# Two buffers instead of three, two small weights moved, and another order of the last tile at the joint of two matrix products

## What was changed

The block buffer of tile t is XB[t % 2] for every tile (before, tile 14 used XB[1] and tile 15 the home of X[0]). BBT moves from the home of XB[1] to that of X[0], and AGW (home: XB[0]) and BBT are fetched after tile 1's xn rows and after tile 14's stores; bias and the first two x1 rows are fetched after all stores. The last tile's quarters go in the order 1, 0, 2, 3, so that xn rows of tile 0 are fetched after its first quarter, and the last two chunks of W after its second. The first two `feed`s leave chunks 14 and 15 for a second pass, and the first `head` comes after all four.

```diff
@@ -105,6 +105,10 @@
     return 1 if s < 2 else s
 
 
+def quarters(t):
+    return [1, 0, 2, 3] if t == 15 else [0, 1, 2, 3]
+
+
 def ybank(t, nn):
     return 2 * ((2 * t + nn // 2) % 4) + nn % 2
 
@@ -165,7 +169,7 @@
     STG = [VH[:, 12 * 2048:13 * 2048], VH[:, 13 * 2048:14 * 2048]]
 
     AGW = WK[:, 28672:30848]
-    BBT = WK[:, 30848:32896]
+    BBT = WK[:, 32896:34944]
     X = [WK[:, 32896:34944], WK[:, 34944:36992]]
     XN = WK[:, 36992:39040]
     XNF = WKF[:, 18496:19520]
@@ -183,11 +187,17 @@
         return 0 if t == 15 else 7 if t == 14 else t // 2
 
     def xpairs(t):
-        n = [14336, 15424, 16448][xb_index(t)]
+        n = [14336, 15424][t % 2]
         return WKF[:, n:n + 1024]
 
+    def xb_index(t):
+        return t % 2
+
+    def xb_uses(t):
+        return t // 2
+
     def xblocks(t):
-        return (XB + [X[0]])[xb_index(t)]
+        return XB[t % 2]
 
     def xn_rows(t):
         return X1R[2] if t == 0 else VH[:, t * 2048:(t + 1) * 2048]
@@ -251,7 +261,7 @@
     d_agw, d_bbt, d_bias = sem("d_agw"), sem("d_bbt"), sem("d_bias")
     d_x1s = [sem("d_x1s%d" % i) for i in range(2)]
     d_x1r = [sem("d_x1r%d" % i) for i in range(3)]
-    d_xns = [sem("d_xns%d" % i) for i in range(3)]
+    d_xns = [sem("d_xns%d" % i) for i in range(2)]
     d_xn = [sem("d_xn%d" % i) for i in range(NT)]
     d_out = [sem("d_out%d" % i) for i in range(3)]
     d_fin = [sem("d_fin%d" % i) for i in range(4)]
@@ -351,25 +361,25 @@
             if t < 15:
                 e.dma_start(wchunk(t - 1, 0, 2048),
                             wt_d.ap()[(t - 1) * 128:t * 128, :]).then_inc(d_w[t - 1], 16)
-            if t == 14:
-                e.wait_ge(d_xns[0], 64 * 7)
-                e.dma_start(AGW, agw_d.ap()).then_inc(d_agw, 16)
             if t == 15:
-                e.wait_ge(multiplied, 4 * 15 + 1)
+                e.wait_ge(multiplied, 4 * 15 + 2)
                 for c in (14, 15):
                     e.dma_start(wchunk(c, 0, 2048),
                                 wt_d.ap()[c * 128:(c + 1) * 128, :]).then_inc(d_w[c], 16)
-                e.wait_ge(multiplied, 64)
-                load_xn(1)
-                e.wait_ge(d_xns[1], 64 * 8)
-                e.dma_start(BBT, bbt_d.ap()).then_inc(d_bbt, 16)
-                for u in range(2, NT):
-                    load_xn(u)
             if t + 1 < NT:
                 u = t + 1
                 e.wait_ge(d_x1s[u % 2], 16 * (u // 2))
                 e.wait_ge(xn_made, u - 1)
                 e.dma_start(X[u % 2], x_d.ap()[u * 128:(u + 1) * 128, :]).then_inc(d_x[u % 2], 16)
+        e.wait_ge(multiplied, 64)
+        load_xn(1)
+        e.wait_ge(d_x1s[0], 16 * 8)
+        e.wait_ge(xn_made, 15)
+        e.dma_start(BBT, bbt_d.ap()).then_inc(d_bbt, 16)
+        e.wait_ge(d_xns[0], 64 * 8)
+        e.dma_start(AGW, agw_d.ap()).then_inc(d_agw, 16)
+        for t in range(2, NT):
+            load_xn(t)
 
     def sync_program(e):
         e.dma_start(PHIT[:, :], phit_d.ap()).then_inc(d_phit, 16)
@@ -410,15 +420,13 @@
             e.dma_start(X1R[t % 3], x1s_d.ap()[t * 128:(t + 1) * 128, :]).then_inc(d_x1r[t % 3], 16)
 
         for t in range(NT):
-            if t == 15:
-                e.wait_ge(multiplied, 4 * 15 + 1)
-                e.dma_start(BIAS, bias_d.ap()).then_inc(d_bias, 16)
-                e.wait_ge(multiplied, 4 * 15 + 2)
-                for k in range(2):
-                    load_x1(k)
             e.wait_ge(x1_half, 2 * t + 2)
             e.dma_start(x1s_d.ap()[t * 128:(t + 1) * 128, :], X[t % 2]).then_inc(d_x1s[t % 2], 16)
             store_xn(t)
+
+        e.dma_start(BIAS, bias_d.ap()).then_inc(d_bias, 16)
+        for k in range(2):
+            load_x1(k)
 
         e.wait_ge(headed, 1)
         e.wait_ge(fed, 4)
@@ -557,7 +565,7 @@
             e.drain()
             e.activation(RS, LV, AF.Exp, scale=-0.5).then_inc(rstd_y, 1)
             if t == 14:
-                e.wait_ge(multiplied, 4 * 15 + 2)
+                e.wait_ge(multiplied, 4 * 15 + 1)
                 e.wait_ge(d_xns[0], 64)
                 e.dma_start(xn_rows(0), xns_d.ap()[0]).then_inc(d_xn[0], 16)
             e.wait_ge(var_x, t + 1)
@@ -728,8 +736,8 @@
 
         for t in range(NT):
             x = X[t % 2]
-            for nn in range(4):
-                e.wait_ge(multiplied, 4 * t + nn + 1)
+            for k, nn in enumerate(quarters(t)):
+                e.wait_ge(multiplied, 4 * t + k + 1)
                 e.bn_stats(ST[:, 6 * nn:6 * nn + 6], bank(ybank(t, nn)))
             e.drain()
             e.bn_aggr(MV, ST).then_inc(var_y, 1)
@@ -751,9 +759,7 @@
             e.bn_aggr(MV3, ST3).then_inc(var_x, 1)
             e.wait_ge(rstd_x, t + 1)
             e.tensor_scalar(XN, x, MV3[:, 0:1], RS3, ALU.subtract, ALU.mult).then_inc(xn_made, 1)
-            if t == 15:
-                e.wait_ge(d_x1s[0], 16 * 8)
-            elif t >= 2:
+            if t >= 2:
                 e.wait_ge(d_xns[xb_index(t)], 64 * xb_uses(t))
             e.drain()
             e.transpose(xpairs(t), XNF).then_inc(turned_x, 1)
@@ -999,9 +1005,9 @@
         for nn in range(1, 4):
             multiply(0, nn, [14, 15])
         for t in range(1, NT):
-            for nn in range(4):
+            for k, nn in enumerate(quarters(t)):
                 u = 2 * t + nn // 2
-                if u >= 4 and nn % 2 == 0:
+                if u >= 4 and k % 2 == 0:
                     e.wait_ge(x1_half, u - 3)
                 if t == 1 and nn == 0:
                     multiply(1, 0, [14, 15])
@@ -1030,16 +1036,16 @@
                 e.wait_ge(turned_out, t)
             e.transpose(PSB[:, 7 * 1024:7 * 1024 + 128], XAS[t % 2], IDENT[:, :]).then_inc(turned, 1)
 
-        def feed(t, nn):
+        def feed(t, nn, lo=0, hi=NCH):
             u = 2 * t + nn // 2
             if nn == 0:
                 e.wait_ge(d_xn[t], 16)
-            if nn % 2 == 0:
+            if nn % 2 == 0 and lo == 0:
                 if u < 3:
                     e.wait_ge(x1_half, 29 + u)
                 else:
                     e.wait_ge(added, u - 2)
-            for c in range(NCH):
+            for c in range(lo, hi):
                 if t == 0 and nn == 0:
                     e.wait_ge(d_w[c], 16)
                 e.matmul(bank(fbank(t, nn)), xn(t, c),
@@ -1053,11 +1059,13 @@
             e.matmul(bank(fbank(t, nn)), XAST[t % 2], BBT[:, nn * 512:(nn + 1) * 512],
                      start=False, stop=True).then_inc(fed, 1)
 
-        feed(0, 0)
-        feed(0, 1)
-        head(0)
+        feed(0, 0, 0, 14)
+        feed(0, 1, 0, 14)
+        feed(0, 0, 14, 16)
+        feed(0, 1, 14, 16)
         feed(0, 2)
         feed(0, 3)
+        head(0)
         feed(1, 0)
         turn(0)
         feed(1, 1)
```

## The computation

```python
def attn(x, W_q, W_kv, W_o):                       # per head of 128 columns
    q, kv = x @ W_q.T, x @ W_kv.T
    qf, kvf = l2norm(fft(q)), l2norm(fft(kv))
    return ifft(qf * cumsum(kvf, axis=1)).real @ W_o.T
def ffn(x, W, b, lora_A, lora_B, gate_w, gate_b):
    logits = x @ gate_w.T + gate_b
    gates, idx = softmax(top2(logits))
    delta = einsum("ner,eor->neo", einsum("nd,erd->ner", x, lora_A), lora_B)
    return x @ W.T + b + sum(delta[idx] * gates)
x = x + layernorm(attn(layernorm(x), ...))
x = x + layernorm(ffn(layernorm(x), ...))
```

## Baseline

| | |
|---|---|
| time, median of 3 runs | 1024.08 us (1022.4 to 1025.05) |
| the profiled execution | 1024.25 us; span of its slowest core (core 0) 1022.7 us |
| spans of cores 0 to 7 | 1022.7, 1021.9, 1014.7, 1020.5, 1018.1, 1017.1, 1015.9, 1017.7 us |
| TensorE, VectorE, ScalarE, GpSimd busy | 96%, 60%, 33%, 7% of the span |
| chain that ended last | TensorE 89%, DMA 4%, VectorE 2% and its queue 2% |
| TensorE's idle time, 700 to 800 us | 4.2 us for VectorE (line 745), 4.0 for the DMA of xn rows, 2.6 for VectorE (line 777) |
| DMA engines busy, 735 to 750 and 765 to 800 us | 0.88 to 1.09 of the stretch |

### One profiled run, no edit

The page is one execution under the profiler, slowest core; times in us unless marked ns, Lnnn a source line. Parts: engine busy times, 40 slices in busy tenths (PEclk is TensorE's granted clock), DMA queues, the critical chain, the costliest instruction groups (busy, mean ns, idle before and its releaser), DMA issues.

```text
span 1022.7 us, 14718 instructions; the slowest of 8 cores (1014.7 to 1022.7 us)
## 1 busy us (share of the span) xinstructions
PE 986.7 (96%) x5172; PEld 479.5 (47%) x5272; DVE 609.7 (60%) x866; ACT 340.1 (33%) x569; POOL 67.8 (7%) x129
## 2 busy tenths in 40 slices
PE   7989999999999999999999999999969899999996
PEld 7444444444444444444444444444434444444442
DVE  2144755554555546565467888788745756557565
ACT  5245766667666655555320000000000000000001
POOL 7000000000000000000001000000120000000000
PEclk9999999999999999999999999999989999999998
DMA  9995554665546312220276898889989633232222
GB/s 132 160 169 101 91 96 84 114 114 90 93 87 113 74 21 42 43 42 1 83 247 114 155 166 158 159 163 156 145 190 293 218 124 109 78 124 90 97 103 83
DMA packets 102408, 120.67 MB, mean 118 GB/s; under 512 B 70848, under 2 KB 79040, under 8 KB 99776
## 3 DMA queue, kind: packets, MB, share of 16 engines
q0 software_dynamic: 18000, 59.29, 35.8%
q1 hardware_dynamic: 84192, 59.91, 20.2%
q10 hardware_dynamic: 144, 0.52, 0.2%
HBM read 129.18 MB, written 41.94 MB: 167 GB/s over the span
## 4 chain that ended last, share of the span: by engine, by line
PE 89%; DMA 4%; DVE 2%; DVEq 2%; issue 1%; ACT 1%; POOL 0%; SPq 0%; ACTq 0%; POOLq 0%
PE PS L878 43%; PE PS L1045 20%; PE PS L975 19%; PE PS L857 2%; DMA xns<-WK 2%; DMA XT<-xt 2%; PE PS L869 1%; PE PS L1021 1%; PE PS L1053 1%; PE PS L914 1%; DVEq L792 0%; DVE WK L745 0%; DVE SM L733 0%; DVEq L747 0%; POOL WK L308 0%
## 5 line engine op out<-in xcount | busy, mean ns | idle before, releaser
L878 PE MATMUL PS<-XT,WK 128*128 128x512 bf16 x1999 | 476.6, 380 | 5.1 <-DMA XT<-xt 2.4
L878 PEld LDWEIGHTS PS<-XT,WK 128*128 128x128 bf16 x2048 | 196.1, 98 | 220.0 <-issue 5.1
L975 PE MATMUL PS<-XT,VH 128*128 128x512 bf16 x1004 | 220.3, 379 | 1.1
L1045 PE MATMUL PS<-WK,VH 128*128 128x512 bf16 x824 | 189.8, 381 | 1.2 <-issue 0.2
L975 PEld LDWEIGHTS PS<-XT,VH 128*128 128x128 bf16 x1024 | 100.2, 98 | 120.8
L621 DVE TENSOR_TENSOR WK<-WK 128x1024 bf16<-128x1024 bf16 x60 | 41.5, 692 | 152.2 <-ACT WK L473 152.2
L1045 PEld LDWEIGHTS PS<-WK,VH 128*128 128x128 bf16 x840 | 81.3, 98 | 95.1 <-issue 2.5
L454 ACT ACTIVATE WK<-PS 128x512 bf16<-128x512 f32 x116 | 68.0, 592 | 59.5 <-PE PS L857 57.4
L473 ACT ACTIVATE WK<-PS 128x1024 bf16<-128x1024 f32 x60 | 61.5, 1025 | 34.4 <-PE PS L878 31.9
L790 DVE TENSOR_TENSOR XT<-PS,XT 128x1024 f32<-128x1024 f32 x31 | 37.9, 1224 | 58.4 <-PE PS L1053 58.4
L478 ACT ACTIVATE WK<-PS 128x512 f32<-128x512 f32 x64 | 38.3, 599 | 77.7 <-PE PS L914 72.2
(11 more groups left out here) (92 smaller groups left out, 685.5 us busy)
## 6 DMA issues: line engine op xcount, KB each, us to landing
out<-XT SPq DMA_DIRECT2D x15, 1024.0 KB, 5.1
WK<-wkv POOLq DMA_DIRECT2D x16, 512.0 KB, 6.5
WK<-wq POOLq DMA_DIRECT2D x16, 512.0 KB, 6.6
WK<-wot POOLq DMA_DIRECT2D x16, 512.0 KB, 8.6
wos<-VH SPq DMA_DIRECT2D x32, 256.0 KB, 8.8
XT<-wos SPq DMA_DIRECT2D x4, 2048.0 KB, 9.0
WK<-x POOLq DMA_DIRECT2D x16, 512.0 KB, 7.9
x1s<-WK SPq DMA_DIRECT2D x16, 512.0 KB, 7.1
```

Source lines behind the costliest of these rows:

```text
L878: op = e.matmul(bank(2 * (i % 2) + r), WF[s % 3][:, c * 256 + r * 128:c * 256 + (r + 1) * 128], XT[:, b * 8192 + c * 512:b * 8192 + (c + 1 ...
L975: op = e.matmul(bank(bk), VH[:, c * 2048 + t * 128:c * 2048 + (t + 1) * 128], XT[:, nn * 8192 + c * 512:nn * 8192 + (c + 1) * 512], start= ...
L1045: e.matmul(bank(fbank(t, nn)), xn(t, c), wchunk(c, nn * 512, (nn + 1) * 512), start=(c == 0), stop=False)
```

## Measured

New time over old: 1.0137, so slower.

The changed kernel took 1038.70 us (median; 1023.97 before): a ratio of 1.0137, 95% interval 1.0112 to 1.0161, so it is slower by 14.7 us. The spans of the eight cores run from 1031.3 to 1037.2 us; the slowest is core 5. In some executions the cores of a die are granted a lower clock and the time is longer (one of the changed kernel's four, 1210.28 us); the times of the experiments are medians without these (with them, 1025.81 instead of 1024.04 us for the kernel with the block loads held, and 1022.63 and 1023.49 instead of 1021.79 and 1022.28 us for the kernel before, timed beside them).

A forecast was written before the change was run, and what follows sets the result against it. TensorE was taken to set the end, held up at the joint between the two big matrix products. Added 9 us (AGW 4.5 and 1.5, bias 3) less 10.9 gave about -2 us: 1022 us, range 1014 to 1031.

The forecast's parts named there:

- What comes off: At the joint of the two products, most of TensorE's waits for first-tile rows and tile 15, with slow restarts: 10.9 us off.
- AGW's wait: TensorE waits for AGW, fetched behind tile 14's block stores and landing about 765: 4.5 us, plus 1.5 for the restart.
- The term that was mis-sized: Tile 14's block stores, ahead of AGW's fetch: estimated to start near 748 and land near 757.
- The bias: Bias and residual rows stand behind tile 15's block stores, which start earlier, ahead of most loads: 3 us delay to first `add_bias`.
- The way to slower that was named: Tile 15's stores crawl amid block loads, bias ten us late, TensorE stands, plus full AGW wait: near 1031 us; slower 0.34.

## Review

### Why the prediction was wrong

The main cause of the slower time: the change puts fetches that the second product wants at once behind block stores. The bias and the first two x1 rows wait for tile 15's stores on SyncE's queue, AGW for the landing of tile 14's. With bias and x1 rows fetched ahead of tile 15's stores, AGW fetched without waiting for tile 14's, and the rest of the change kept, the kernel took 1013.88 us instead of 1038.70: these places cost 24.8 us (23.1 when each kernel is set against the kernel before that was timed beside it). The rest of the change gives some 8 to 10 us (1013.88 against 1022.28 us; ratio 0.9903, interval 0.9869 to 0.9938).

- What comes off (forecast: 10.9 us). Right in mechanism and nearly in size: after the change the feeds start without a wait and `head` no longer waits for tile 15, and with the late fetches put forward the kernel is 8 to 10 us faster than before. The 10.9 us were read from core 0, which set the time but whose two waits, 8.2 us together, were the longest of all; on the other cores they came to 4.3 to 6.6. How much of it belongs to the order of the quarters, the buffers or the split feeds was not tried.
- AGW's wait (forecast: 4.5 us and 1.5 of restart). The mechanism was right, the size too small: 8.4 us on the slowest core, and 2.7 us of slow matmuls. The term that was mis-sized is the duration given to tile 14's stores, 9 us. It was taken from a stretch where they needed 6.5 us from first issue to landing and the DMA engines had gaps (0.64 busy from 755 to 760 us). They started even earlier than estimated, at 744.7 instead of 748, but among other traffic (DMA engines 0.98 to 1.13 busy from 745 to 755 us) needed 14.7 us, and AGW itself 9.5 instead of 7.6.
- The bias (forecast: 3 us of delay). This is the step that failed and turned the sign. It rested on the sentence that tile 15's stores now start "ahead of most loads". They did start ahead, but by 1.4 us only: at 758.5 on core 5 (765.1 before), with the block loads at 759.9 (758.3 before), all 13 issued within 7.3 us. With the loads held away the stores still need 7.3 us to land, so a lead of 1.4 us does not take them past the crowd. The bias landed at 795.1; TensorE waited 14.7 us and lost 2.7 more in restarting. With the block loads held until the bias was there, the stores landed after 7.3 instead of 19.7 us, that wait was gone, and the kernel took 1024.04 us. So it is the meeting of the two that made the bias late, and that is shown.
- The x1 rows got no price of their own; in the changed kernel the bias hides them. With only the bias put forward the kernel took 1033.18 us: VectorE then waited for x1 rows. With bias and AGW forward it took 1033.57 us, VectorE waiting 18.3 us for x1 rows. With bias and x1 rows forward it fell to 1028.98 us, and with AGW too to 1013.88.
- The way to slower that was named is the one that happened, but its end, 1031 us, was too low, and the range ended there: it took ten us for the bias where the waits and restarts came to 17.4, and AGW's part was undersized beside it.
- The parts don't add up one by one. AGW put forward alone brings 6.0 us (1032.73 us), since TensorE then stands longer at the bias; put forward after bias and x1 rows it brings 15.1. Nearly a whole wait can hide behind another.

### What to carry to other kernels

When a fetch is moved behind a store in a queue, ask what else uses the DMA engines at the moment when that store will now run, and take its duration from such a moment, not from a quiet one. A store of many small pieces beside a flood of large loads can land nearly three times as late; that is free as long as nothing that is soon wanted stands behind it. Where several fetches are late at the same place, undoing one shows only the next: put all of them forward before judging what the rest of a change is worth.

### What the runs showed of the hardware

- Small-piece stores and bulk loads got packets through one for one (268 against 267 in 3 us) though one kind moved 0.03 MB and the other 0.97: four stores of 128 KB landed after 19.7 us (median) instead of the 7.3 that they took with the bulk loads held.
- A crowded queue holds the issuing engine as well: SyncE's four store issues of tile 15 took 10.66 us on the slowest core of the changed kernel and 26.7 to 33.6 us in four of the experiments, against 3.75 us with the block loads held; where they went in within 2.79 us (core 0 of the changed kernel), the bias's one issue behind them took 12.17 us. Whatever the engine has to issue next is late by that, before its own transfer has begun.
- After a stand of 14.7 us the granted clock was 0.50, and 14 matmuls needed 5.86 us instead of 3.19. The Trainium skill ("TensorE: Matmul & The Clock Gate", "Wait — 56ns, not 53.3ns?") gives 426.7 ns from start to start at this width for the slow clock; 5.86 us over 14 is 419 ns, and the trace agrees within 2%.
